# Audio tower on one core: the third norm of the gated layers takes one mean from TensorE and subtracts it on VectorE

## The edit

TensorE makes one mean over both blocks per lane (two multiplications in place of four). VectorE subtracts that mean from each block, from SBUF and PSUM to SBUF, in place of the copy. ScalarE squares the result out of SBUF, after VectorE.

```diff
@@ TensorE
-                for c in range(2):
-                    for l in lanes:
-                        if c == 0:
-                            pe.wait_ge(sem("gated"), k1(g, l, 1, 2))
-                        for k in range(2):
-                            last = mm(bank1(l, c)[:, 0:T], K("center2" if k == c else "cross2"),
-                                      g_buf(l, "xcos")[:, k * T:(k + 1) * T], start=(k == 0), stop=(k == 1))
-                        last.then_inc(sem("n3_xc"), 1)
+                for l in lanes:
+                    pe.wait_ge(sem("gated"), k1(g, l, 1, 2))
+                    for k in range(2):
+                        last = mm(bank1(l, 0)[:, 0:T], K("mean2"), g_buf(l, "xcos")[:, k * T:(k + 1) * T],
+                                  start=(k == 0), stop=(k == 1))
+                    last.then_inc(sem("n3_mean"), 1)
                 yield
                 for l in lanes:
                     pe.wait_ge(sem("n3_sq"), k1(g, l, 1, 2))
-                    pe.wait_ge(sem("n3_xcs"), k1(g, l, 0, 2))
@@ ScalarE
                 for c in range(2):
                     for l in lanes:
-                        act.wait_ge(sem("n3_xc"), k1(g, l, c, 2))
-                        go(g_buf(l, "rope")[:, (2 + c) * TP:(2 + c) * TP + T], bank1(l, c)[:, 0:T], ACT.Square)\
+                        act.wait_ge(sem("n3_xcs"), k1(g, l, c, 2))
+                        go(g_buf(l, "rope")[:, (2 + c) * TP:(2 + c) * TP + T], g_buf(l, "rope")[:, c * TP:c * TP + T], ACT.Square)\
                             .then_inc(sem("n3_sq"), 1)
@@ VectorE
                 for c in range(2):
                     for l in lanes:
-                        dve.wait_ge(sem("n3_sq"), k1(g, l, c, 2))
-                        nc.vector.tensor_copy(g_buf(l, "rope")[:, c * TP:c * TP + T], bank1(l, c)[:, 0:T])\
-                            .then_inc(sem("n3_xcs"), 1)
+                        dve.wait_ge(sem("n3_mean"), n1(g, l))
+                        tt(g_buf(l, "rope")[:, c * TP:c * TP + T], g_buf(l, "xcos")[:, c * T:(c + 1) * T],
+                           bank1(l, 0)[:, 0:T], ALU.subtract).then_inc(sem("n3_xcs"), 1)
                 yield
                 for c in range(2):
                     for l in lanes:
                         dve.wait_ge(sem("n3_rstd"), 2 * n1(g, l))
-                        dve.wait_ge(sem("n3_xcs"), k1(g, l, c, 2))
+                        dve.wait_ge(sem("n3_sq"), k1(g, l, c, 2))
```

## The computation

```python
def _conv_module(x, ln_g, ln_b, w, b, cw, cb):
    mu = jnp.mean(x, axis=-1, keepdims=True)
    var = jnp.mean(jnp.square(x - mu), axis=-1, keepdims=True)
    xn = (x - mu) * jax.lax.rsqrt(var + 1e-05) * ln_g + ln_b
    h = jax.nn.silu(xn @ w + b)
    hp = jnp.pad(h, ((0, 0), (1, 1), (0, 0)))
    conv = hp[:, :-2] * cw[:, 0] + hp[:, 1:-1] * cw[:, 1] + hp[:, 2:] * cw[:, 2] + cb
    return h + conv
...
o_gate = jax.nn.sigmoid(u * v_hat)
gated = u_hat * v * o_gate
return _conv_module(gated, out_ln_g, out_ln_b, out_w, out_b, out_cw, out_cb) + x
```

## Where the time went without the edit

| what | before |
|---|---|
| time, median of 3 runs | 1372.94 us |
| time of the profiled execution | 1372.26 us |
| its span | 1370.5 us |
| TensorE busy | 1164.1 us (85%) |
| VectorE busy | 769.6 us (56%) |
| ScalarE busy | 679.3 us (50%) |
| mean granted TensorE clock | 0.922 |

### One profiled run, no edit

One profiled execution on the slowest core, in us unless ns is written; L12 is line 12 of the kernel. 1 busy time (PEld: TensorE's weight loads), 2 busy tenths in 40 slices (PEclk: granted clock), 3 DMA queues, 4 the chain that ended last, 5 costly groups with the idle time before them and its releaser, 6 DMA issues.

```text
span 1370.5 us, 33114 instructions
## 1 busy us (share of the span) xinstructions
PE 1164.1 (85%) x13172; PEld 809.8 (59%) x13173; DVE 769.6 (56%) x1571; ACT 679.3 (50%) x1127; POOL 301.9 (22%) x337
## 2 busy tenths in 40 slices
PE   5798898879999988868689889979899886999982
PEld 3454554545555556867355555546555555999981
DVE  2766666565565642635457567476666545444445
ACT  3666656434555545634345445534544544565540
POOL 1302022102222140142412112011123403304206
PEclk9999998888999997989689999989999997999995
DMA  7000000021000001132500000000001001212213
GB/s 274 18 0 1 1 0 0 1 104 36 2 2 2 2 18 31 49 84 55 200 3 20 2 20 19 2 20 1 20 15 31 17 10 47 70 46 75 63 39 91
DMA packets 42030, 51.02 MB, mean 37 GB/s; under 512 B 8464, under 2 KB 36112, under 8 KB 40624
## 3 DMA queue, kind: packets, MB, share of 16 engines
q1 hardware_dynamic: 37296, 39.77, 9.0%
q0 software_dynamic: 4608, 9.45, 2.5%
HBM read 31.93 MB, written 17.27 MB: 36 GB/s over the span
## 4 chain that ended last, share of the span: by engine, by line
PE 64%; DVE 15%; ACT 8%; POOL 5%; issue 5%; DMA 2%; DVEq 0%; ACTq 0%; SPq 0%; POOLq 0%
PE ps L718 35%; PE ps L1076 6%; PE ps L1249 3%; PE ps L1128 3%; POOL big L642 2%; DVE big L2124 2%; PE ps L796 2%; ACT big L1287 2%; PE ps L786 2%; PE ps L1246 2%; PE ps L992 2%; POOL big L608 2%; PE ps L989 2%; PE ps L975 2%; PE ps L1003 1%
## 5 line engine op out<-in xcount | busy, mean ns | idle before, releaser
L718 PE MATMUL ps<-big 16*64 16x64 f32 (+6 forms) x5616 | 322.4, 284 | 23.9 <-ACT big L1287 9.0
L718 PEld LDWEIGHTS ps<-big 16*64 16x64 f32 (+4 forms) x5616 | 269.4, 160 | 86.9 <-ACT big L1287 40.9
L718 PE MATMUL ps<-big,cst 128*128 128x376 f32 (+3 forms) x400 | 165.6, 541 | 43.7 <-ACT big L1380 25.2
L718 PEld LDWEIGHTS ps<-big,cst 128*128 128x128 f32 x400 | 75.6, 211 | 104.5 <-ACT big L1380 34.1
L1287 ACT ACTIVATE big<-ps 128x744 f32<-128x744 f32 (+1 forms) x96 | 75.6, 787 | 87.1 <-PE ps L718 86.0
L1076 PE MATMUL ps<-big 128*128 x832 | 113.0, 279 | 5.2 <-DVE big L1928 2.9
L1583 DVE TENSOR_REDUCE big<-ps 128x2 f32<-128x742 f32 (+1 forms) x96 | 88.6, 928 | 48.3 <-PE ps L718 36.1
L2124 DVE TENSOR_TENSOR big<-ps,cst 128x768 f32<-128x768 f32 x64 | 58.3, 953 | 97.1 <-PE ps L718 97.1
L718 PE MATMUL ps<-big,lay 128*128 128x376 f32 x256 | 102.2, 537 | 12.6 <-DVE big L2145 7.4
L1451 ACT ACTIVATE big<-big 128x1024 f32 (+1 forms) x104 | 92.7, 892 | 39.6 <-PE ps L718 25.3
L642 POOL DMA_INDIRECT big<-slot_y,slot_no x72 | 68.0, 945 | 187.7 <-DMA slot_y<-big 167.0
(11 more groups left out here) (227 smaller groups left out, 1971.9 us busy)
## 6 DMA issues: line engine op xcount, KB each, us to landing
big<-slot_x SPq DMA_DIRECT2D x26, 256.0 KB
slot_y<-big SPq DMA_DIRECT2D x26, 256.0 KB
lay<-in_lay SPq DMA_DIRECT2D x8, 581.0 KB, 3.8
slot_x<-h_all SPq DMA_DIRECT2D x4, 1024.0 KB, 13.3
big<-in_w SPq DMA_DIRECT2D x2, 2048.0 KB, 10.6
big<-in_xcol SPq DMA_DIRECT2D x8, 289.8 KB
big<-in_wa SPq DMA_DIRECT2D x1, 2048.0 KB, 8.0
big<-in_wb SPq DMA_DIRECT2D x1, 2048.0 KB, 12.5
```

The costliest lines, as they stand in the source:

```text
L718: return mm(out, w, x, start=True, stop=True)
```

## A guess before measuring

VectorE's order was taken to bound the overlapped pairs, with TensorE's saving becoming idle time. About 0.5 us lost there and 1.4 gained in the last pair gave 1 us faster: 1371.9 us, range 1368 to 1376.5.

## On the chip

About level: a run takes 0.5% more time than it did.

After the change the kernel took 1382.26 us (median of 22 runs, 1375.02 to 1387.17), and 1374.63 us before it (median of 22 runs on the same chips). The ratio is 1.005, with a 95% interval of 1.0033 to 1.0067: slower by about 7 us. The profiled execution took 1380.78 us, its span is 1379.0 us.

What follows compares the result with a forecast made beforehand.

Steps and rivals of the forecast that it cites:

- In the overlapped pairs VectorE's taps hold the subtractions up: First three pairs' norms in the gated stage: subtractions wait for the next pair's taps; Silu 0.1 to 0.3 us later each.
- The last pair gains 1.1 to 1.6 us: Last pair's norm, with no follower: VectorE is free, so Ln and the stage's end come 1.1 to 1.6 us earlier.
- The gated stage as a whole gains about 1 us: Sum over four pairs: 0.5 us lost in the overlapped three, about 1.4 gained in the last; 1 us faster, 0.1%.
- the rest of the program is unchanged: Everything outside the gated stage: claimed to stay as it was, beside the 1 us gain.
- The strongest slower way: TensorE, idling more, gets a lower clock in one more stretch like 200 to 250 us: 5.5 us; slower by over 0.5%: 0.08.

## Looking back

### Why the prediction was wrong

The prediction was 1 us faster, at 1371.9 us within 1368 to 1376.5; measured was 7 us slower, at 1382.26.

- *In the overlapped pairs VectorE's taps hold the subtractions up, and TensorE's saved 2.6 us become idle time.* Right. The follower's Silu came 5.86 us behind the norm's begin and 5.92 before; forecast was 0.1 to 0.3 us later. The four subtractions took 1.88 us, where 2.1 were put. That VectorE was the step's new limit is shown by the kernel before with half of this multiplication left out, where squares wait for TensorE alone: there the Silu came 3.42 us behind the norm's begin, the kernel was 0.6% faster (1367.19 us), and its gated stage 13 us shorter in the trace.
- *The last pair gains 1.1 to 1.6 us.* Right: Ln (the first step of the reciprocal root) came 6.1 us behind the norm's begin, and 7.6 before.
- *The gated stage as a whole gains about 1 us.* Right in direction, and about 2 us in the traces. From the begin of the first norm to the last additions it took 210.8, 210.9, 213.4 and 213.5 us in the four traces with the stage of before (all edits among them lie behind it), and 208.8, 208.9, 211.4 and 211.7 in the four with the stage of after. Each set falls into a short and a long pair of traces; the two traces shown above are a short one of before and a long one of after that began 0.9 us earlier, and so they end the stage at the same time. Run alone, the stage took 303.4 to 305.6 us after and 302.3 to 309.5 before, which doesn't resolve 2 us.
- *Beside that gain, "the rest of the program is unchanged".* This is the step that failed: a term put at nothing without a reason. The code is unchanged, its time isn't. The change altered where the gated stage ends against the moments at which TensorE's granted clock changes between 2.4 and 1.2 GHz: the clock fell 2.4 us after the begin of the stage's last additions before, and 0.8 us after it with the change. Some 200 us later, at the end of the softmax part, ScalarE holds TensorE up for 0.89 us, and from there the clock goes down. Counted from the multiplication behind that gap, the clock fell after 2.5 us before the change, and came back to 2.4 GHz for 7 us in between; after the change it fell after 1.4 us and stayed at 1.2 GHz for 34 us. The same work took 30.6 us before and 36.0 after, 5.4 us more.
- *The strongest slower way: TensorE idles more and is granted a lower clock, 1377 to 1379 us.* The right engine and about the right size, at the wrong place. It was priced in the gated stage, at 200 to 250 us, where the granted clock is 0.83 after and was 0.81 before. Between 85 and 300 us the four traces with the stage of after have 39.9 to 46.6 us at the lower clock, and the four with that of before 37.8 to 44.4: no clear difference, and the stage got no longer. That TensorE's idle time costs the stage something isn't excluded: with the multiplications given back it had 32.4 us at the lower clock and took 206.6 us, in one trace.

**Main cause.** It is that stretch of TensorE at 1.2 GHz at the end of the softmax part: 5.4 us more, the largest part of the 7 us. Its length goes with the place of the work against the clock's changes. Over nine traces of whole kernels the stretch is 30.6 to 30.7 us in the three where the clock fell 2.3 to 2.5 us behind the gap, and 35.9 to 36.3 us in the six where it fell 0.8 to 1.6 us behind it. The place was moved in both directions. The kernel before, with 1.0 us of TensorE work added near 400 us so that the clock fell 1.5 us behind the gap, got the long stretch (36.0 us) and took 1381.95 us, 1.0035 of before (1.0009 to 1.006). The kernel after, with 2.4 us added so that the clock fell 2.3 us behind the gap, got the short one (30.7 us), and was 2.6 us faster than without the added work on the same chip (1379.34 and 1381.97 us). With TensorE's multiplications given back in the norm, but the subtraction kept, the place, the short stretch and the time of before came back (1372.97 us, 0.9985, 0.9962 to 1.0008); part of that time is its shorter gated stage.

The stretch is shown; that it costs a whole run its full 5.4 us is not shown each time. Two kernels with the long stretch lost less: the kernel after with multiplications of one column added took 1378.92 us, 1.0022 of before (0.9999 to 1.0045), and the kernel before moved by 1.8 us (the clock fell 0.8 us behind the gap, the stretch is 36.3 us) took 1374.97 us, 1.0005 (0.9985 to 1.0025), because the later parts gave the loss back in its trace.

The mean granted clocks of the runs without a trace fit this. On one chip the kernel after had 237.6 us at 1.2 GHz (mean of 12 runs) and the kernel before 219.1 (29 runs), 18.5 us more, of which the stretch has 13.6. The kernel before with 1.0 us added had 230.7, and the kernel after with 2.4 us added 229.7 (12 runs each). From run to run a kernel's time rises by 0.33 (before, 26 runs) to 0.47 us (after, 22 runs) with each us at the lower clock, so by that slope 18.5 us are worth 6 to 9 us (an estimate).

*What the Trainium skill has on it.* Its page "TensorE: Matmul & The Clock Gate", section "Part 1: The HAM clock gate", says that the gate's measuring runs freely and isn't reset when a kernel starts. The traces agree as far as they go: the first fall came anywhere from 37.5 to 41.6 us behind the span's start. By that alone one would expect the place at 300 us to differ from run to run; here it did not: the clock fell 2.4 to 2.5 us behind the begin of the last additions in all four traces with the stage of before, and 0.65 to 0.80 us behind it in all four with the stage of after.

**Open.** That the gated stage ends at a fixed place against the clock was seen, and why was not tested. A second loss was not tested either. Between 850 and 1000 us, where all kernels have the same code, the five traces with half of the TensorE work in the norm have 23.9 to 27.3 us at the lower clock and lose 2.6 to 4.7 us against the trace of before; the three others with the full work have 13.7 to 17.1 us there (20.5 before) and lose nothing. With the 2 us gained in the gated stage and 5.4 lost in the stretch, this would about make up the 7 us, but from 700 us to the end the traces lie anywhere from 11 us less to 7 us more than that of before. So the place decides the stretch, and what is left of it at the end depends on later parts too.

### What to carry to other kernels

A change that leaves the length of its own stage alone can still move the later stages against the changes of TensorE's clock; a later stage can then run longer or shorter at the lower clock, at a price that no row of the edited stage shows (here 5.4 us, some 200 us later). Before a result within 1% is credited to the edit, compare the granted clock by stretch over the whole span, and move the later work by a microsecond or two with harmless TensorE work: if added work makes the kernel faster, or one microsecond costs five, the edit isn't what is being measured. And work saved on one engine is worth something only where the next engine in the chain is free to use it: here VectorE's order decided, and halving the same multiplications without the new wait was worth 0.6%.

### What the runs showed of the hardware that was not expected

The place of the work against the clock's changes is not left to chance, although the first fall came at 37.5 to 41.6 us in eleven traces. At the end of the gated stage, the fall came 2.3 to 2.5 us behind the begin of the last additions in all five traces with the full TensorE work in the norm, and 0.65 to 0.91 us behind it in all six with half of it. The granted clock of the two stretches of 2 us behind that point, in the kernel before (297.3 us), and then after the change:

```profile
297.30:299.30 2.00, 0.61 (x4) 0.52 (x4) 2.00 (x5) 0.92 (x1) 0.00 (x0) 1.00 0.00 0
299.30:301.30 2.00, 1.20 (x8) 0.47 (x8) 0.75 (x2) 0.37 (x1) 0.00 (x0) 0.61 0.99 262
```

```profile
297.30:299.30 2.00, 0.97 (x4) 0.93 (x4) 2.00 (x5) 0.95 (x1) 0.00 (x0) 0.70 0.08 16
299.30:301.30 2.00, 1.27 (x9) 0.47 (x8) 0.72 (x2) 0.34 (x1) 0.00 (x0) 0.50 0.96 262
```

In the kernel after, TensorE waited for 0.89 us ahead of 34 us at 1.2 GHz, in which it was busy for 19.1 of every 20 us: a high busy share and a low clock stood side by side, and the share was no sign of the full clock.
